# Last stage of a cross-attention and expert kernel: normalised rows formed by TensorE from centred output weights, their squares summed by TensorE, and low-half products put last in two slabs

## The chip, the cores and the metric

The kernel runs on all 8 cores of one Trainium2 chip. Each core works alone on 128 of the 1,024 rows (half a batch element); the cores do not talk to each other. The time is the device time in microseconds of the slowest core. PE is TensorE, DVE is VectorE, ACT is ScalarE, POOL is GpSimd, SP issues the large transfers.

## What is computed

Four residual steps on x (4 x 256 x 256): a one-head cross-attention, a top-2-of-8 expert network with a shared expert, a 32-head cross-attention with rotary positions, and a second top-2-of-8 expert network with a shared expert. The part that the change touches is the join of the last two:

```python
x = x + _L1_xattn_ref(_layernorm(x), ctx_1024, pos, pos, Wq, Wkv, Wout, bout)
#   inside: return attn @ Wout + bout
x = x + _L1_ffn_ref(_layernorm(x), gate_w, w1, b1, w2, b2, shared_w1, ...)
#   inside: h = gelu(x @ w1 + b1), logits = x @ gate_w, top two, y = gates * (h @ w2 + b2)
# _layernorm(x) = (x - mean) / sqrt(var + 1e-5)
```

## The kernel before

It is written out by hand, engine by engine: each engine's list of instructions stands in a block of its own (SP, POOL, PE, ACT, DVE in the file's order), and semaphores are the only link between them. Nothing reorders the work: an instruction that waits holds up everything behind it on its engine.

**Data.** 16-bit products are made in three parts: each fp32 operand is split into an fp16 high half (`_h`) and an fp16 low rest (`_l`), and high x high, high x low and low x high are accumulated. The splits are made by ACT (high) and POOL or DVE (low). PSUM is one tensor `bank` of eight banks.

**First expert stage.** `hidden0(s)` on PE makes the gate and up products of slab s (five slabs of 384 columns, the last 224). It takes three kinds of products for the gate (two chunks of 128 rows each), then the same for up; the kind that uses the low half of the weights (`hid0_l`) waits for `hid0_low[s]`. POOL makes those low halves, slab after slab (L393, L398), apart from two pieces that DVE makes (L1049). `turn0` turns the activations that DVE leaves (`act0_ready`), `down0` multiplies them by the down weights. `context_values` (the values' product of the second attention, two fp32 products of 256 columns) stands behind `hidden0(1)`.

**Second attention.** Eight groups of four heads. For each, `natural` makes logits for the row maximum (DVE, L1207), `logits` makes them turned, ACT takes the exponent, `values` multiplies by the values. DVE copies the results out of PSUM in three pieces (`take_values`, L1184; the last one is ACT's, L956); PE turns them back (`back`, L688); DVE divides by the sums (`divide`, L1192 and L1193). `back(0, ...)` of the first two groups stands on PE ahead of `logits(14)`, `logits(15)` and `values(6)`, and waits for the first `take_values`. Meanwhile POOL splits the weights of the last stage: L413, L415 (high) and L420 (low) of 128 x 1280 elements each, one behind the other, until about 58.9 us.

**The join.** `attn_turn(k)` (L694) turns half of the attention's output, ACT copies it (L959), `project(k)` (L698) multiplies by `wout`. DVE adds the residual and sums the row (L1215), makes the mean (L1218) and the centred and scaled rows (L1220). ACT squares and sums them (L962). PE turns the rows (L460), ACT and DVE split them into halves (L807, L1043), DVE makes the reciprocal root in three Newton steps (L1227, L1228).

**Last expert stage.** `hidden1(n)`, n = 0 to 6, are the products with `w1`; `factor_row()` (L753) turns the root into a row, and stands behind `hidden1(1)`. DVE multiplies by it (`normed`), ACT takes the gelu, DVE weights it with the gate (`weighted`, L1251), ACT or DVE makes the high half, POOL or DVE the low (L445), and `down1(n)` (L276 to L278 with `w_h,hid_l`) multiplies by `w2`. The products `stirred` (L454) have no result that is read.

Of the kernel before, what the change touches and what calls it, by code (L numbers as in the profile page):

```python
# [18 lines left out]
P = 128  # L19
B, S, D = 4, 256, 256  # L20
# [59 lines left out]
def xattn_moe_kernel(nc, ctx_in, tok_in, att_in, hid0_in, down0_in, w1_in, w2_in, b2_in, bout_in, out):  # L80
    with ExitStack() as ctx:
# [25 lines left out]
        stir = sb("stir", P, 512, dt=F16)  # L107
        ident16, spare, spare_v = sb("ident16", P, P, dt=F16), sb("spare", P, 4), sb("spare_v", P, 1)
# [8 lines left out]

        start, factor = sb("start", P, 1), {s: sb(f"factor_{s}", P, 1) for s in "bc"}
# [91 lines left out]

        row_psum, row_ready, hid1_psum, hid1_ready, act1T_ready, y_ready = (
# [13 lines left out]
        Y0, Y1 = bank[:, 6, 0:D], bank[:, 5, 0:D]  # L225
        ATTN_T = [bank[:, 7, 0:P], bank[:, 4, 0:P]]
# [133 lines left out]
        def _(pool):  # L360
# [11 lines left out]
            g.memset(zero[:], 0.0).then_inc(zero_set, 1)  # L372
            g.memset(comb[1][:], 2.0)
# [74 lines left out]
        def _(pe):  # L448
# [62 lines left out]
            def hidden0(s):  # L511
                if s >= 2:
                    pe.wait_ge(act0_ready, s - 1)

                kinds = [(xnT_h, hid0_h, hid0_high[s], xnT_high["b"]), (xnT_l, hid0_h, None, xnT_low["b"])]
                kinds.insert(1 if s == 0 else 2, (xnT_h, hid0_l, hid0_low[s], None))
                for w, place in enumerate((gate0_place(s), up0_place(s))):
                    for kind, (rows, weights, weights_ready, rows_ready) in enumerate(kinds):
# [10 lines left out]
                    last.then_inc(hid0_psum, 1)  # L529
                    if s == 0 and w == 0:  # L530
                        gate0()
# [44 lines left out]
            context_values(0)  # L576
            context_values(1)
# [118 lines left out]
            def project(k):  # L696
                pe.wait_ge(attnT_ready, k + 1)
                last = mm(Y1, attnT[:, k], wout[:, k], start=(k == 0), stop=(k == DC - 1))  # L698
                if k == DC - 1:
                    last.then_inc(y1_psum, 1)  # L700
# [30 lines left out]
            project(0)  # L731
            attn_turn(1)
            project(1)
# [30 lines left out]
            def down1(n):  # L764
                if n == 0:
                    pe.wait_ge(w2_low, 2)
                pe.wait_ge(act1T_high[n], 1)
# [33 lines left out]
        def _(sc):  # L801
# [155 lines left out]
            for k in range(DC):  # L957
                sc.wait_ge(attnT_psum, k + 1)
                copy(attnT[:, k], ATTN_T[k]).then_inc(attnT_ready, 1)  # L959
            act(spare[:, 3:4], spare[:, 0:1], ACT.Gelu)  # L960
            sc.wait_ge(sum_ready, 1)
            act(xnT["c"][:], xc[:], ACT.Square, scale=rstd["q"][:, 0:1], bias=less_c[:], accum_out=square_c[:]).then_inc(square_ready, 1)  # L962
            turn_high("c")
# [35 lines left out]
        def _(dve):  # L999
# [179 lines left out]
            v.tensor_tensor(xb_bout[:], xb[:], bout_s[:], ALU.add).then_inc(base_ready, 1)  # L1179
# [6 lines left out]
            def divide(piece):  # L1186
# [6 lines left out]
                v.tensor_tensor(attn[:].rearrange("p (h d) -> p h d", d=HD)[:, hs], slots[:, :, 0:HD],  # L1193
                                orec[:, hs].unsqueeze(2).to_broadcast([P, HG * len(groups), HD]), ALU.mult).then_inc(attn_ready, 1)
# [14 lines left out]
            for piece in range(len(PIECES) - 1):  # L1209
                take_values(piece)  # L1210
            for piece in range(len(PIECES)):
                divide(piece)
            dve.wait_ge(base_ready, 1)
            dve.wait_ge(y1_psum, 1)
            link(v.scalar_tensor_tensor(xc[:], Y1, 1.0, xb_bout[:], ALU.mult, ALU.add, accum_out=sum_c[:]))  # L1215


            v.tensor_scalar(less_c[:], sum_c[:], -1.0 / D, rstd["q"][:, 0:1], ALU.mult, ALU.mult).then_inc(sum_ready, 1)  # L1218
            dve.wait_ge(sum_ready, 1)
            v.tensor_scalar(xn["c"][:], xc[:], rstd["q"][:, 0:1], less_c[:, 0:1], ALU.mult, ALU.add).then_inc(xn_ready["c"], 1)  # L1220
            dve.wait_ge(square_ready, 1)
            link(v.tensor_scalar(nhalf["c"][:], square_c[:], -0.5 / D, eps_c[:, 0:1], ALU.mult, ALU.add))
# [12 lines left out]
            turn_low("c")  # L1235
# [35 lines left out]
            normed(4)  # L1271
            dve.wait_ge(rows_psum, 1)
# [10 lines left out]
            low1(6)  # L1283
            dve.wait_ge(y2_psum, 1)
# [66 lines left out]
```

## Time and profile before

| | us |
|---|---|
| time, median of 2 runs | 76.13 (76.07 to 76.19) |
| the profiled execution's own time | 75.95 |
| its span, first to last instruction, slowest core (6) | 74.0 |
| spans of all cores | 72.3 to 74.0 |
| PE busy | 64.7 (87%) |
| DVE busy | 49.7 (67%) |
| POOL busy | 49.5 (67%) |
| ACT busy | 42.8 (58%) |

The chain that ended last is 70% PE, 7% DVE, 7% ACT, 5% transfers and 4% POOL. The granted clock of TensorE is 0.999 to 1.000 on all cores. Times in the rows count from the start of the span. A busy share of an engine says only how much it had to do; whether an instruction sets the end is read from who waits for it.

### The profile page before, as it was taken

To read this page: it belongs to the slowest core of one execution; us is meant where nothing else is said; L and a number is where in the kernel's file an instruction comes from. 1 tells how busy PE (TensorE), PEld (TensorE's weight loads), DVE (VectorE), ACT (ScalarE), POOL (GpSimd) and SP (SyncE) were. 2 spreads that over 40 slices of the span, in tenths; PEclk is the share of its full clock that TensorE was granted. 3 is DMA by queue.
4 is the path that set the end of the run, shared out by engine and by line. 5 is a ranking of instruction groups with operands and counts; after the bars stand their busy time and mean duration, and the time that the engine had idled before them with its cause. 6 is when DMAs were issued, how large, how long until landed. Compare 5 with 4: busy or idle time off the path is not lost.

```text
span 74.0 us, 1593 instructions; the slowest of 8 cores (72.3 to 74.0 us)
## 1 busy us (share of the span) xinstructions
PE 64.7 (87%) x543; PEld 41.9 (57%) x543; DVE 49.7 (67%) x161; ACT 42.8 (58%) x108; POOL 49.5 (67%) x77
## 2 busy tenths in 40 slices
PE   2969989699699999999899789999999888999950
PEld 1233726246285857988583246676675435896730
DVE  2949288888696998220784798777925268879720
ACT  3902087599969832240884269767974481598400
POOL 7904742989999999993305899999999800045700
PEclk9999999999999999999999999999999999999999
DMA  0998999999999369995022240000000000000002
GB/s 9 252 178 256 269 305 335 340 317 297 372 330 302 116 173 342 344 356 225 18 53 57 68 105 14 0 0 0 9 0 0 0 0 0 9 0 0 0 0 71
DMA packets 3145, 10.22 MB, mean 138 GB/s; under 512 B 601, under 2 KB 1346, under 8 KB 3010
## 3 DMA queue, kind: packets, MB, share of 16 engines
q1 hardware_dynamic: 2994, 10.09, 44.6%
q8 instruction: 4, 0.07, 0.3%
q10 hardware_dynamic: 144, 0.04, 0.3%
q14 instruction: 3, 0.02, 0.1%
HBM read 9.47 MB, written 0.13 MB: 130 GB/s over the span
## 4 chain that ended last, share of the span: by engine, by line
PE 70%; DVE 7%; ACT 7%; DMA 5%; POOL 4%; issue 3%; DVEq 0%; ACTq 0%
PE bank L527 9%; PE bank L555 8%; PE bank L676 6%; PE bank L660 6%; DMA ctx_s<-in_ctx 5%; POOL hid_l L398 4%; PE bank L634 4%; PE bank L276 3%; PE bank L278 3%; PE bank L277 3%; PE bank L454 3%; PE bank L493 3%; PE bank L542 2%; PE bank L602 2%; PE bank L688 2%
## 5 line engine op out<-in xcount | busy, mean ns | idle before, releaser
L940 ACT ACTIVATE hid_h<-bank 128x512 f32<-128x512 f32 x16 | 9.6, 605 | 2.4 <-PE bank L660 2.3
L454 PE MATMUL bank<-stir 128*128 128x512 f16 x30 | 9.8, 438 | 1.3 <-POOL stir L370 1.3
L420 POOL TENSOR_TENSOR w_l<-w_s,w_h 128x1280 f16<-128x1280 f32 x4 | 10.5, 2620 | 0.3
L398 POOL TENSOR_TENSOR hid_l<-hid_s,hid_h 128x768 f16<-128x768 f32 (+1 forms) x6 | 9.8, 1662 | 0.3 <-ACT hid_h L818 0.3
L1207 DVE TENSOR_REDUCE qa<-bank 128x4 f16<-128x1024 f32 x7 | 8.5, 1228 | 1.3 <-PE bank L634 1.3
L445 POOL TENSOR_TENSOR hid_l<-hid_l 128x128 f16<-128x128 f32 (+1 forms) x6 | 3.3, 561 | 8.0 <-ACT hid_l L980 6.8
L555 PE MATMUL bank<-down_s,act0T 128*128 128x256 f32 (+1 forms) x28 | 6.7, 379 | 0.0
L818 ACT CAST hid_h<-hid_s 128x768 f16<-128x768 f32 (+1 forms) x8 | 5.9, 788 | 0.0
L660 PE MATMUL bank<-qmT,kz 128*128 128x128 f16 x60 | 5.2, 219 | 0.4 <-ACT qmT L934 0.3
L454 PEld LDWEIGHTS bank<-stir 128*128 128x128 f16 x30 | 3.2, 109 | 4.0 <-POOL stir L370 1.3
L660 PEld LDWEIGHTS bank<-qmT,kz 128*128 128x128 f16 x60 | 4.0, 98 | 2.3 <-ACT qmT L934 1.0
L555 PEld LDWEIGHTS bank<-down_s,act0T 128*128 128x128 f32 (+1 forms) x28 | 5.0, 190 | 0.5
L527 PE MATMUL bank<-hid_l,xnT_h_b 128*128 128x384 f16 (+1 forms) x20 | 4.6, 313 | 0.7 <-POOL hid_l L398 0.7
L676 PE MATMUL bank<-hid_h,va 128*32 128x128 f32 x128 | 5.2, 279 | 0.0
L393 POOL TENSOR_TENSOR hid_l<-hid_s,hid_h 128x384 f16<-128x384 f32 x4 | 3.6, 914 | 2.3 <-ACT hid_h L826 2.2
L527 PE MATMUL bank<-hid_h,xnT_h_b 128*128 128x384 f16 (+1 forms) x20 | 4.6, 312 | 0.1
L634 PE MATMUL bank<-kz,qT 128*128 128x512 f16 x16 | 4.6, 382 | 0.0
L527 PE MATMUL bank<-hid_h,xnT_l_b 128*128 128x384 f16 (+1 forms) x20 | 4.6, 313 | 0.0
L874 ACT ACTIVATE half<-bank,half_factor 128x384 f32<-128x384 f32 (+1 forms) x5 | 2.9, 572 | 2.7 <-PE bank L527 2.7
L1055 DVE SCALAR_TENSOR_TENSOR both<-half,bank 128x384 f32<-128x384 f32 (+1 forms) x5 | 2.6, 517 | 2.1 <-ACT half L874 2.1
L276 PE MATMUL bank<-xnT_h_c,w_h 128*128 128x128 f16 x20 | 3.6, 219 | 0.3 <-DVE xnT_l_c L1043 0.3
L415 POOL CAST w_h<-w_s 128x1280 f16<-128x1280 f32 x3 | 3.8, 1252 | 0.0
(236 smaller groups left out, 166.8 us busy)
## 6 DMA issues: line engine op xcount, KB each, us to landing
hid_s<-in_hid SPq DMA_DIRECT2D x4, 768.0 KB, 10.8
w_s<-in_w SPq DMA_DIRECT2D x2, 1280.0 KB, 25.1
down_s<-in_down SPq DMA_DIRECT2D x1, 896.0 KB, 16.5
down_s<-in_down SPq DMA_DIRECT2D x1, 768.0 KB, 15.2
att_s<-in_att SPq DMA_DIRECT2D x1, 517.0 KB, 17.5
hid_s<-in_hid SPq DMA_DIRECT2D x1, 448.0 KB, 14.4
ctx_s<-in_ctx SPq DMA_DIRECT2D x1, 257.0 KB, 4.0
att_s<-in_att SPq DMA_DIRECT2D x1, 256.0 KB, 4.8
```

Source lines behind the costliest of these rows:

```text
L276: nc.tensor.matmul(to, ah, bh, start=first, stop=False)
L398: g.tensor_tensor(hid0_l[:, part], hid0_s[:, part], hid0_h[:, part], ALU.subtract).then_inc(hid0_low[s], 1)
L420: g.tensor_tensor(rest_of, src, high, ALU.subtract).then_inc(low, 1)
L454: mm(bank[:, k, 0:512], stir[:, 0:P], stir[:], start=True, stop=True)
L527: last = mm(place, rows["b"][:, c * P:(c + 1) * P], part, start=(kind == 0 and c == 0), stop=(kind == len(kinds) - 1 and c == DC - 1))
L555: last = mm(Y0, act0T[0:m, c], down0_s[0:m, c], start=(c == 0), stop=(c == NC0 - 1))
L634: last = mm(natural_place(g)[:, 2 * k:2 * k + 2], qT1[:, g], kz[:, 2 * k:2 * k + 2, g], start=True, stop=True)
L660: last = mm(logits_place(i)[:, j, t], kz[0:deep, 2 * k + j, g, t * P:(t + 1) * P], rows, start=True, stop=True)
L676: last = mm(place[r, at:at + P], va[:, t, HG * g + j], wT[:, (2 * g + j // 2) % WRING, j % 2, t], start=(t == 0), stop=(t == KT - 1))
L818: copy(hid0_h[:, piece0(s, k)], hid0_s[:, piece0(s, k)]).then_inc(hid0_high[s], 1)
L940: act(wT[:, i % WRING].rearrange("p j t q -> p (j t q)"), logits_place(i).rearrange("p j t q -> p (j t q)"), ACT.Exp, scale=SCALE).then_in ...
L1207: v.tensor_reduce(qa[:, HG * g:HG * (g + 1), MAXROW], natural_place(g), X, ALU.max, negate=True).then_inc(nmax_ready, 1)
```

## The change

Five things are done together.

1. `Wout` is centred on DVE: each row's mean over the output columns is taken off (`wout_sum`, `wout_c`, kept in the buffers `xn_a` and `xn_b`). This stands on DVE behind the last row maximum and ahead of the first `take_values`. The residual with bias is summed at its making, centred and scaled too (`xn_c`).
2. `divide` also multiplies by the attention's row factor. PE then makes the last stage's rows already turned: `project_rows(k)` (centred weights times the turned output) plus `residual_rows` (the centred residual times the identity) in the banks where before the turned rows stood. DVE makes both halves from there. `project` itself follows on PE, and its sum with the residual (`xc`) is made later, ahead of `weighted(2)`.
3. The squares are made by ACT from the turned rows, and summed over partitions by two products with a column of ones (`square_sums`).
4. The eight `stirred` products and `turn("c")` go; `hidden1(2)` moves ahead of `factor_row()`; ACT's table load for the gelu moves behind the squares.
5. In slabs 1 and 2 of the first expert stage the products with the weights' low halves come last, and in slab 1 `context_values` stands ahead of them.

```diff
+                if s in (1, 2):
+                    order = [(0, range(2)), (1, range(2)), (0, range(2, 3)), (1, range(2, 3))]
+                    if s == 1 and n == 2:
+                        context_values(0)
+                        context_values(1)
...
-            def project(k):
+            def project_rows(k):
                 pe.wait_ge(attnT_ready, k + 1)
-                last = mm(Y1, attnT[:, k], wout[:, k], start=(k == 0), stop=(k == DC - 1))
+                pe.wait_ge(wout_ready, DC)
+                for c in range(DC):
+                    last = mm(XNT["c"][c], wout_c[k][:, c * P:(c + 1) * P], attnT[:, k], start=(k == 0), stop=(k == DC - 1))
+            def residual_rows():
+                pe.wait_ge(xn_ready["c"], 1)
+                for c in range(DC):
+                    mm(XNT["c"][c], xn["c"][:, c * P:(c + 1) * P], ident, start=False, stop=False)
+            def square_sums():
+                pe.wait_ge(sqT_ready, DC)
+                for c in range(DC):
+                    last = mm(SUM_SQ, xnT["c"][:, c * P:(c + 1) * P], ones[:], start=(c == 0), stop=(c == DC - 1))
...
-            stirred(0, 5)
-            turn("c")
-            stirred(0, 3)
             hidden1(0)
             gate1()
             hidden1(1)
+            hidden1(2)
             factor_row()
-            hidden1(2)
...
+            link(v.tensor_reduce(wout_sum[:], wout, X, ALU.add))
+            link(v.tensor_scalar(wout_sum[:], wout_sum[:], -1.0 / D, None, ALU.mult))
+            for k in range(DC):
+                v.tensor_scalar(wout_c[k][:], wout[:, k], wout_sum[:, k:k + 1], None, ALU.add).then_inc(wout_ready, 1)
+            link(v.reciprocal(std_q[:], rstd["q"][:]))
+            take_values(0)
+            v.tensor_scalar(less_c[:], sum_c[:], -1.0 / D, rstd["q"][:, 0:1], ALU.mult, ALU.mult).then_inc(sum_ready, 1)
+            dve.wait_ge(sum_ready, 1)
+            v.tensor_scalar(xn["c"][:], xb_bout[:], rstd["q"][:, 0:1], less_c[:, 0:1], ALU.mult, ALU.add).then_inc(xn_ready["c"], 1)
...
             normed(4)
+            dve.wait_ge(y1_psum, 1)
+            v.scalar_tensor_tensor(xc[:], Y1, std_q[:, 0:1], xb_bout[:], ALU.mult, ALU.add).then_inc(xc_ready, 1)
```

On DVE, from the end of the row maxima to the first division, before (L1184 is `take_values`):

```order
L1208 TENSOR_SCALAR eps_c<-rstd_q 128x1
L1184 COPY hid_h<-bank 128x512
L1184 COPY hid_h<-bank 128x256
L1192 RECIPROCAL orec<-bank 128x16
L1193 TENSOR_TENSOR hid_l<-bank,orec 128x128
```

The same place now (L1220 is `take_values`; `xn_a` and `xn_b` hold the centred weights):

```order
L1245 TENSOR_SCALAR eps_c<-rstd_q 128x1
L1248 TENSOR_REDUCE wout_sum<-att_s 128x2
L1249 TENSOR_SCALAR wout_sum<-wout_sum 128x2
L1251 TENSOR_SCALAR xn_a<-att_s,wout_sum 128x256
L1251 TENSOR_SCALAR xn_b<-att_s,wout_sum 128x256
L1252 RECIPROCAL std_q<-rstd_q 128x1
L1220 COPY hid_h<-bank 128x512
L1254 TENSOR_SCALAR less_c<-sum_c,rstd_q 128x1
L1256 TENSOR_SCALAR xn_c<-xb_bout,rstd_q,less_c 128x256
L1220 COPY hid_h<-bank 128x256
L1228 RECIPROCAL orec<-bank 128x16
```

Five instructions have come between the last row maximum and the first copy of the values, and two behind it. On PE, from the turning back of the second piece to the last stage's first product, before:

```order
L688 MATMUL bank<-tok_s,hid_h 128x128 x2
L694 MATMUL bank<-tok_s,hid_l 128x128
L688 MATMUL bank<-tok_s,hid_h 128x128 x2
L698 MATMUL bank<-att_s,hid_l 128x256
L694 MATMUL bank<-tok_s,hid_l 128x128
L698 MATMUL bank<-att_s,hid_l 128x256
L454 MATMUL bank<-stir 128x512 x5
L460 MATMUL bank<-tok_s,xn_c 128x128 x2
L454 MATMUL bank<-stir 128x512 x3
L276 MATMUL bank<-xnT_h_c,w_h 128x128
```

And now (L702 turns back, L708 turns the output, L715 is `project_rows`, L722 `residual_rows`, L726 `project`, L733 `square_sums`):

```order
L702 MATMUL bank<-tok_s,hid_h 128x128 x2
L708 MATMUL bank<-tok_s,hid_l 128x128
L702 MATMUL bank<-tok_s,hid_h 128x128 x2
L715 MATMUL bank<-hid_l,xn_a 128x128 x2
L708 MATMUL bank<-tok_s,hid_l 128x128
L722 MATMUL bank<-tok_s,xn_c 128x128 x2
L715 MATMUL bank<-hid_l,xn_b 128x128 x2
L726 MATMUL bank<-att_s,hid_l 128x256 x2
L733 MATMUL bank<-ones,xnT_c 128x1 x2
L281 MATMUL bank<-xnT_h_c,w_h 128x128
```

Behind the second turning of the output there are now eight fp32 products where there were one and the eight stirring ones with a turn of the rows.

## Rows read from the trace of the kernel before

**Rows 1.** Span and granted clock by core; here the slowest.

```profile
core 6: 74.0 us, clock 1.000
```

**Rows 2.** Chain of waits, 57 to 64 us: start us, us, what.

```profile
58.01 0.30 PE bank L694
...
58.33 0.27 ACT hid_l L959
...
58.65 0.71 PE bank L698 x2
...
61.39 0.49 DVE xnT_l_c L1043 x2
...
63.15 0.32 PE bank L753
```

**Rows 3.** Timeline, 51 to 57 us: start us, us, engine, line, operation.

```profile
51.49 1.23 DVE L1207 TENSOR_REDUCE qa<-bank 128x4 f16<-128x1024 f32 x1 [0.38 <-PE bank L634]
...
52.39 2.62 POOL L420 TENSOR_TENSOR w_l<-w_s,w_h 128x1280 f16<-128x1280 f32 x1
...
52.87 0.69 DVE L1184 COPY hid_h<-bank 128x512 f32<-128x512 f32 x1
...
54.00 0.44 PE L688 MATMUL bank<-tok_s,hid_h 128*128 128x128 f32 x2
...
54.95 1.25 POOL L415 CAST w_h<-w_s 128x1280 f16<-128x1280 f32 x1
...
56.28 2.61 POOL L420 TENSOR_TENSOR w_l<-w_s,w_h 128x1280 f16<-128x1280 f32 x1
```

**Rows 4.** Groups by form on DVE, 13 to 74 us: busy us, mean ns.

```profile
L1201 DVE TENSOR_REDUCE qa<-bank 128x2 f16<-128x512 f32 x2 | 1.3, 692 | 1.3 <-PE bank L634 1.3
...
L1192 DVE RECIPROCAL orec<-bank 128x8 f32<-128x8 f32 x2 | 0.4, 208 | 0.5 <-PE bank L688 0.4
...
L1167 DVE TENSOR_SCALAR xn_q<-xb,less_q 128x256 f32<-128x256 f32 x1 | 0.4, 354 | 0.0
```

**Rows 5.** Timeline of POOL and DVE, 22 to 27 us.

```profile
22.79 1.65 POOL L398 TENSOR_TENSOR hid_l<-hid_s,hid_h 128x768 f16<-128x768 f32 x1
...
23.53 1.73 DVE L1049 TENSOR_TENSOR hid_l<-hid_s,hid_h 128x768 f16<-128x768 f32 x1 [0.58 <-ACT hid_h L818]
...
24.42 1.73 POOL L398 TENSOR_TENSOR hid_l<-hid_s,hid_h 128x448 f16<-128x448 f32 x1
...
25.18 1.45 DVE L1049 TENSOR_TENSOR hid_l<-hid_s,hid_h 128x448 f16<-128x448 f32 x1
```

**Rows 6.** Timeline of core 3, POOL and DVE, 7 to 9 us.

```profile
7.41 0.21 POOL L386 TENSOR_SCALAR series<-series 128x24 f32<-128x24 f32 x1
...
7.97 0.34 DVE L1034 TENSOR_SCALAR xn_a<-tok_s,mv_a 128x256 f32<-128x256 f32 x1
8.03 0.35 POOL L386 TENSOR_SCALAR series<-series 128x24 f32<-128x24 f32 x1
```

**Rows 7.** Timeline of PE, two waits in the first expert stage.

```profile
19.69 0.50 PE L527 MATMUL bank<-hid_l,xnT_h_b 128*128 128x384 f16 x2 [0.74 <-POOL hid_l L398]
...
28.05 0.31 PEld L542 LDWEIGHTS bank<-tok_s,act 128*128 128x128 f32 x3 [0.49 <-DVE act L1155]
```

**Rows 8.** Six fp32 products (timeline); three fp32 products of 256 columns (chain).

```profile
37.01 1.60 PE L602 MATMUL bank<-att_s,xnT_q 128*128 128x64 f32 x12 [0.20 <-ACT xnT_q L823]
...
24.70 1.30 PE bank L555 x6
```

**Rows 9.** Timeline, 60 to 71 us, the last expert stage.

```profile
60.91 0.21 DVE L1222 TENSOR_SCALAR nhalf_c<-square_c,eps_c 128x1 f32<-128x1 f32 x1 [0.32 <-ACT xnT_c L962]
...
66.43 0.42 DVE L1251 SCALAR_TENSOR_TENSOR hid_l<-hid_h,bank 128x256 f32<-128x256 f32 x1 [0.39 <-PE bank L760]
...
69.12 1.13 POOL L445 TENSOR_TENSOR hid_l<-hid_l 128x256 f16<-128x256 f32 x2 [0.29 <-ACT hid_l L980]
...
69.97 0.27 PE L276 MATMUL bank<-w_h,hid_l 128*128 128x256 f16 x1
```

More of the change, by code:

```diff
@@ L516, in hidden0 @@
                 kinds.insert(1 if s == 0 else 2, (xnT_h, hid0_l, hid0_low[s], None))
-                for w, place in enumerate((gate0_place(s), up0_place(s))):
-                    for kind, (rows, weights, weights_ready, rows_ready) in enumerate(kinds):
+                places = (gate0_place(s), up0_place(s))
+                order = [(w, kinds_of) for w in range(2) for kinds_of in (range(3),)]
+                if s in (1, 2):
+                    order = [(0, range(2)), (1, range(2)), (0, range(2, 3)), (1, range(2, 3))]
+                for n, (w, kinds_of) in enumerate(order):
+                    place = places[w]
+                    if s == 1 and n == 2:
+                        context_values(0)
+                        context_values(1)
+                    for kind in kinds_of:
+                        rows, weights, weights_ready, rows_ready = kinds[kind]
                         for c in range(DC):
@@ L528, in hidden0 @@
                                       stop=(kind == len(kinds) - 1 and c == DC - 1))
-                    last.then_inc(hid0_psum, 1)
+                    if kinds_of[-1] == len(kinds) - 1:
+                        last.then_inc(hid0_psum, 1)
                     if s == 0 and w == 0:
@@ L730, in _ @@
             back(2, PIECES[2][0])
-            project(0)
+            project_rows(0)
             attn_turn(1)
-            project(1)
+            residual_rows()
+            project_rows(1)
+            project()
+            square_sums()
             def hidden1(n):
@@ L1208, in _ @@
             link(v.tensor_scalar(eps_c[:], rstd["q"][:], rstd["q"][:, 0:1], -0.5 * EPS, ALU.mult, ALU.mult))
-            for piece in range(len(PIECES) - 1):
+            dve.wait_ge(att_loaded, 16)
+            dve.wait_ge(base_ready, 1)
+            link(v.tensor_reduce(wout_sum[:], wout, X, ALU.add))
+            link(v.tensor_scalar(wout_sum[:], wout_sum[:], -1.0 / D, None, ALU.mult))
+            for k in range(DC):
+                v.tensor_scalar(wout_c[k][:], wout[:, k], wout_sum[:, k:k + 1], None, ALU.add).then_inc(wout_ready, 1)
[4 more added lines that the diff above has]
+            v.tensor_scalar(xn["c"][:], xb_bout[:], rstd["q"][:, 0:1], less_c[:, 0:1], ALU.mult, ALU.add).then_inc(xn_ready["c"], 1)
+            for piece in range(1, len(PIECES) - 1):
                 take_values(piece)
@@ L1212, in _ @@
                 divide(piece)
[L1213 to L1222, printed above, removed]
+            for c in range(DC):
+                cols = slice(c * P, (c + 1) * P)
+                dve.wait_ge(xcT_psum, c + 1)
+                if c == 1:
+                    dve.wait_ge(sqT_ready, 1)
+                v.tensor_copy(xnT_h["c"][:, cols], XNT["c"][c]).then_inc(xnT_high["c"], 1)
+                dve.wait_ge(xnT_high["c"], c + 1)
+                v.tensor_tensor(xnT_l["c"][:, cols], XNT["c"][c], xnT_h["c"][:, cols], ALU.subtract).then_inc(xnT_low["c"], 1)
+            dve.wait_ge(sq_psum, 1)
+            link(v.tensor_scalar(nhalf["c"][:], SUM_SQ, -0.5 / D, eps_c[:, 0:1], ALU.mult, ALU.add))
             guess_root("c", factor["c"])
@@ L1283, in _ @@
             low1(6)
+            dve.wait_ge(xc_ready, 1)
             dve.wait_ge(y2_psum, 1)
```

37 lines of the change are left out of this document (24 added, 13 removed).

## The prediction

> **What bounds the kernel now.** I read the spans of the cores first: core 6 is the slowest with 74.0 us and a granted clock of 1.000 [rows 1], so neither a slow core nor the clock is in question, and the rest is read on core 6. Then the chain of waits. It is PE nearly throughout; the places where another engine holds PE are what a change can win. The largest is the join of attention and last expert stage: PE turns the second half of the output at 58.01 (call this moment T), ACT copies it at 58.33, PE projects at 58.65, DVE and ACT make sum, mean, squares and halves until 61.88, and the root is ready for its turn only at 63.15 [rows 2]. That is 5.14 us from T in which PE does little that counts. Third, the timeline just ahead of it, to see which engines have room for the work that the change moves there: DVE ends its last row maximum at 52.72 and copies the values at 52.87, PE turns them back at 54.00, and POOL is in the middle of long splits of 2.62, 1.25 and 2.61 us [rows 3]. Fourth, the end: PE's product at 69.97 begins 0.18 us after POOL's low half (69.12, the first of two, 0.67 of the 1.13 us) [rows 9]. So the last stage is held by the chain of DVE, ACT and POOL, not by PE's count of products.
>
> **Part 1, the low halves last in two slabs: 0.** PE waits 0.74 us for POOL's low halves before 19.69 [rows 7]. Now it has eight products and the values' product to do meanwhile, and could be about 0.5 us ahead afterwards. But the next wait ends elsewhere: the turn at 28.05 waits for DVE's activation [rows 7], and DVE is there because its two splits end at 26.63 (25.18 + 1.45) [rows 5]. The first of them, ready at 23.53, stands behind POOL's piece that runs from 22.79 to 24.44; readier by half a microsecond it would be behind the same piece. So the 0.5 us is lost at that turn. Value taken 0; bounds 0 and -0.5.
>
> **Part 2, centring on DVE ahead of the values' copy: +3.4.** First without any meeting with POOL. The sum over 512 columns costs 0.69 by the row maximum over 512 columns (692 ns), two subtractions with a pointer 0.35 each (354 ns) overlapping by about 0.1, the reciprocal 0.2 (208 ns), the small scaling 0.15 to 0.2 [rows 4]. From 52.87 this ends at 54.55; the values' copy of 0.69 ends at 55.25. PE wanted it at 54.00, and `logits(14)`, `logits(15)`, `values(6)`, `values(7)` and all that leads to T stand behind that wait, none of it doable by another engine first. That is +1.2 (1.25, of which a little is PE's own start).
>
> Now POOL. The rows show that DVE and POOL instructions can exclude each other. DVE's split of 768 columns, issued at 23.53, ends at 25.26: it runs only once POOL's piece has ended at 24.44. POOL's next, 448 columns, takes 1.73 us where its share of 1.65 us is 0.96: it runs behind DVE. DVE's second, issued at 25.18, ends 0.48 us behind POOL's 26.15 [rows 5]. They alternate, each waiting for the other's whole instruction. Those DVE splits read two tensors. A subtraction with a pointer, SBUF to SBUF, 128 x 256, meets POOL as well: on core 3 POOL's small step takes 0.35 us instead of 0.21 when it is issued 0.06 us behind such an instruction [rows 6]. The two centring instructions are exactly this form. So I place them in POOL's schedule [rows 3]: the sum ends at 53.56, the small scaling at 53.75, the first subtraction is issued at 53.8 and gets through at 55.01 (52.39 + 2.62), ending about 55.15. POOL's cast, due at 54.95, goes next for 1.25 us, to 56.4. The second subtraction ends at 56.55, the reciprocal at 56.75, the values' copy at 57.45. Against 54.00 PE is 3.4 us late. The centred residual `xn_c` then waits for POOL's last split, to about 59.2, and the second copy of values ends at 59.65; PE wants that only behind `values(7)`, at about 59.9, so it costs nothing (without that cover, some 0.5). The bounds are 1.2, no meeting, and 6.1, in which the small scaling meets POOL too (rival 1).
>
> The Trainium skill (page SBUF — State Buffer, section Who interferes with whom) has it that copies, casts and tensor_scalar in a two-port mode take a port pair that VectorE shares with GpSimd, that whoever issues first keeps it for the whole instruction, and that tensor_reduce never does. The trace agrees for the subtraction (0.35 against 0.21 us).
>
> **Part 3, the join itself: -0.64.** Six fp32 products with 128 x 128 weights take 1.60 us, 0.267 each, and three of 256 columns 1.30, 0.433 each [rows 8]. From T on PE: turn 0.12, residual rows 0.53, until T + 0.65, when ACT's copy (end 58.60, T + 0.59) has landed as well [rows 2]; rows of the second half 0.53, T + 1.2; project 0.87, T + 2.07; square sums 0.53, T + 2.6. DVE's halves (four instructions of about 0.25) end near T + 2.2, ACT's squares (0.3 each, the copy's 0.27 being the nearest row) at T + 1.97; both are hidden behind `project`. So the first product of the last stage starts at T + 2.6 where DVE's halves ended at T + 3.87 before. The root, however: its first step comes at T + 2.75 instead of T + 2.90 [rows 9], and the 0.49 us of low halves [rows 2] no longer stand between it and the Newton steps. 0.15 + 0.49 = 0.64. PE has `hidden1(0)` to `hidden1(2)` done at T + 4.1 and waits for the root until T + 4.5; what it gained beyond 0.64 it spends waiting, since the end hangs on the element chain [rows 9]. The added `xc` (0.42) fills the 0.39 us that DVE sat idle for the weight rows at 66.43 [rows 9]; with the rows earlier it is DVE's turn that decides, and that is counted in the 0.64. The longer `divide` and `xb_bout` cost 0.1 at most, beside others' work. ACT's table load has over 1 us of room before the root's row. Bounds -0.3 and -1.1.
>
> **The sum.** 74.0 + 0 + 3.4 - 0.64 = 76.8 us of span. The profiled execution took 75.95, 1.95 beyond its span, which gives 78.7; the median is 0.18 above the profiled one, so on the median's scale 78.9.
>
> **The rivals.**
>
> *1. The small scaling waits too: 81.6.* `wout_sum` (128 x 2) is also a tensor_scalar from SBUF to SBUF. If it needs POOL to be out of the way it runs at 55.01, the first subtraction only behind the cast, at 56.3, and the second behind the whole next split, at 59.05; the copy of the values ends at 60.15, 6.1 us late. 76.13 + 6.1 - 0.64 = 81.6. No row shows an instruction of so few columns beside a busy POOL in a form that could tell. By the page's section named above any tensor_scalar with an even count would take the pair, which is this case.
>
> *2. No meeting with POOL: 76.7.* If the subtractions slip past POOL, +1.2 - 0.64 = +0.56. For it speaks only that the meetings in the rows are of few forms; against it core 3's row.
>
> *3. Faster: 74.7 or less.* If PE's head start carries to the end (the first products 1.3 earlier, `hidden1(2)` with its 0.66 in the wait for the root) and the 0.5 of part 1 survives, the join gives 2.4 to 2.6, and with +1.2 for an undisturbed centring the time is 74.7 to 74.9; it is over 2% faster once the centring costs less than 1.1. Against it: the wait at 69.97, and the 0.69 + 0.69 us alone that must run between 52.87 and 54.00.
>
> *4. The granted clock falls.* PE's wait of 3.4 to 6.1 us is longer than any it has now, and the stirring products are gone. The clock stood at 1.000 in all of the execution before [rows 1], so there is no row of its price here; if the 2.8 us of PE work from the wait to T ran at 1.2 instead of 2.4 GHz, up to 2 us would come on top: 80.9 or 83.6.
>
> **How the numbers follow.** Likeliest, 78.9: 0.40 (its own range 78.2 to 79.6). Rival 1: 0.33. Rival 4 on top of either: 0.07. Rival 2: 0.13. Rival 3: 0.05, and 0.02 for anything else without a change. The range from 76.6 to 83.6 leaves out rival 3 and the far ends. A change of 2%, 1.5 us, is about what a measurement of this kernel can tell from none. Slower by over 2%: 0.40 + 0.33 + 0.07 = 0.80; within: 0.15; faster: 0.05.
>
> **What would show it.** In the profile after: two DVE subtractions into `xn_a` and `xn_b` that last far beyond 0.35 us and end just behind POOL's splits; PE idle ahead of the first turning back, 3.4 us (6.1 by rival 1, with `wout_sum` itself long; 1.2 by rival 2); the turn at 28.05 no earlier; T to the root's turn 4.5 instead of 5.14. The prediction is wrong if those subtractions last 0.35 us, or if PE's products of the last stage end by more than 0.64 nearer to T.

## The result and the profile after

| | before | changed |
|---|---|---|
| time, median (us) | 76.67 (10 runs, 75.67 to 81.48) | 83.28 (11 runs, 82.47 to 84.84) |
| ratio, with its 95% interval | | 1.092 (1.086 to 1.098) |
| the profiled execution's own time | 75.95 | 83.46 |
| its span, slowest core | 74.0 (core 6) | 81.7 (core 1) |
| granted clock by core | 0.999 to 1.000 | 0.936 to 0.958 |
| PE busy | 64.7 (87%) | 67.4 (83%) |
| DVE busy | 49.7 (67%) | 57.1 (70%) |

The changed kernel is 9% slower. The medians here take in every run, while a ratio leaves out those in which the chip was in a slower state, so a ratio is not the quotient of two medians. The forecast was 78.9 us (3.6% slower); the time lies inside the range of 76.6 to 83.6, at its far end, where rival 1 and rival 4 stood together.

The page of the changed kernel shows both causes at once: the granted clock by slice (each digit 2.04 us), and one group with 5.8 us of idle time before it (columns: busy us, mean ns, idle before and what ended it).

```profile
PEclk9999999999999999999999999999755599999999
...
L702 PE MATMUL bank<-tok_s,hid_h 128*128 128x128 f32 x8 | 2.7, 435 | 5.8 <-DVE hid_h L1220 5.8
```

PE waited 5.8 us for the first copy of the values (`take_values`, L1220), and TensorE's clock stood lower in the slices from about 57 to 65 us.

What DVE did in that wait is in its timeline (start us, us, engine, line, operation); these are the rows that answer to [rows 3]:

```profile
51.55 1.23 DVE L1244 TENSOR_REDUCE qa<-bank 128x4 f16<-128x1024 f32 x1 [0.39 <-PE bank L648]
52.69 0.20 DVE L1245 TENSOR_SCALAR eps_c<-rstd_q 128x1 f32<-128x1 f32 x1
52.93 0.69 DVE L1248 TENSOR_REDUCE wout_sum<-att_s 128x2 f32<-128x512 f32 x1
53.65 1.44 DVE L1249 TENSOR_SCALAR wout_sum<-wout_sum 128x2 f32<-128x2 f32 x1
55.13 1.28 DVE L1251 TENSOR_SCALAR xn_a<-att_s,wout_sum 128x256 f32<-128x256 f32 x1
56.33 2.76 DVE L1251 TENSOR_SCALAR xn_b<-att_s,wout_sum 128x256 f32<-128x256 f32 x1
...
59.20 0.69 DVE L1220 COPY hid_h<-bank 128x512 f32<-128x512 f32 x1
```

And POOL's, in the same stretch:

```profile
52.45 2.62 POOL L426 TENSOR_TENSOR w_l<-w_s,w_h 128x1280 f16<-128x1280 f32 x1
55.01 1.25 POOL L421 CAST w_h<-w_s 128x1280 f16<-128x1280 f32 x1
56.34 2.60 POOL L426 TENSOR_TENSOR w_l<-w_s,w_h 128x1280 f16<-128x1280 f32 x1
```

Three DVE instructions end 0.02 to 0.15 us behind the ends of three POOL instructions: the scaling of two columns at 55.09 (POOL 55.07), the first subtraction at 56.41 (POOL 56.26), the second at 59.09 (POOL 58.94). The sum (TENSOR_REDUCE) and the 128x1 step before it run beside the same split at their own durations.

On PE (timeline) the first turning back starts here, for 54.00 in [rows 3]:

```profile
59.94 0.69 PE L702 MATMUL bank<-tok_s,hid_h 128*128 128x128 f32 x2 [5.81 <-DVE hid_h L1220]
```

A measure that no shift at the start touches: from the end of the last row maximum to this instruction it was 1.28 us before (52.72 to 54.00) and is 7.16 now (52.78 to 59.94). So PE is 5.88 us late. I use this figure, "late by", for every experiment. It is 5.86 to 5.91 on all eight cores.

The clock, from the windows of one us (window, its length, then busy share and count of PE, PEld, DVE, ACT and POOL, then the granted clock, and last two columns on transfers; PEld is TensorE's loading of weights):

```profile
58.00:59.00 1.00, 0.00 (x0) 0.00 (x0) 1.00 (x1) 0.00 (x0) 0.94 (x1) 0.67 0.00 0
...
64.00:65.00 1.00, 1.00 (x9) 0.87 (x5) 0.21 (x1) 0.37 (x1) 0.00 (x0) 0.50 0.00 0
65.00:66.00 1.00, 1.00 (x7) 0.56 (x6) 0.78 (x3) 0.27 (x1) 0.00 (x0) 0.92 0.00 0
```

The clock was at 1.00 (2.4 GHz) until 58, fell to 0.50 (1.2 GHz) while PE was idle, and came back only at about 65.2, after five us of full work: the shares of 0.67 and 0.92 put the fall at about 58.3, so it stood at half for some 6.8 us. So all but the last us of PE's work from the wait's end to T ran at half clock. T, the second turn of the output, starts at 66.03 in the chain of waits: 6.09 us behind the wait's end, where it was 4.01 before (54.00 to 58.01). That is 2.08 us.

From T on, the chain of waits (start us, us, what) and the root's turn in the timeline of PE:

```profile
66.03 0.26 PE bank L708
...
68.86 0.23 DVE nhalf_c L1272
```

```profile
70.67 0.32 PE L790 MATMUL bank<-tok_s,factor_c 128*128 128x128 f32 x1 [0.33 <-DVE factor_c L1278]
```

The root's turn stands at T + 4.64 where it stood at T + 5.14 [rows 2]: 0.50 gained. The last addition of the kernel starts at 79.06, T + 13.03; before it started at 71.47, T + 13.46: 0.43 gained at the end.

The sum on the profiled executions: 5.88 late, 2.08 for the clock, 0.43 gained, 7.5 in all, against 81.7 - 74.0 = 7.7 of span. The stretch behind the last row maximum can be read on every core: from the end of the last row maximum to the last addition, before took 18.74 to 18.76 us on its eight cores and the changed kernel 26.13 to 26.54, 7.4 to 7.8 more. I call it "the late stretch" below.

### The profile page after: what moved, and what is told of

The parts are those of the page before. It is cut to its first block, busy times and chain, and to the rows that moved or that the text cites. A ratio compares the mean times of both kernels' runs of the same rounds, so it can differ in the third digit from the quotient of the medians.

```text
span 81.7 us, 1616 instructions; the slowest of 8 cores (79.3 to 81.7 us)
## 1 busy us (share of the span) xinstructions
PE 67.4 (83%) x549; PEld 44.5 (54%) x549; DVE 57.1 (70%) x168; ACT 42.2 (52%) x106; POOL 49.4 (60%) x78
## 4 chain that ended last, share of the span: by engine, by line
PE 48%; DVE 27%; ACT 10%; issue 7%; DMA 5%; POOL 1%; DVEq 0%; ACTq 0%
PE bank L571 6%; PE bank L690 5%; DMA ctx_s<-in_ctx 5%; PE bank L674 4%; PE bank L648 4%; DVE hid_l L1085 4%; ACT hid_h L853 3%; PE bank L460 3%; DVE xn_b L1251 3%; DVE act L1191 3%; PE bank L702 3%; PE bank L499 3%; DVE hid_h L1293 2%; PE bank L616 2%; DVE both L1091 2%
## 5 line engine op out<-in xcount | busy, mean ns | idle before, releaser
L460 PE MATMUL bank<-stir 128*128 128x512 f16 x22 | 8.2, 482 | 1.3 <-POOL stir L375 1.3
L702 PE MATMUL bank<-tok_s,hid_h 128*128 128x128 f32 x8 | 2.7, 435 | 5.8 <-DVE hid_h L1220 5.8
L690 PE MATMUL bank<-hid_h,va 128*32 128x128 f32 x128 | 6.0, 314 | 0.0
L674 PE MATMUL bank<-qmT,kz 128*128 128x128 f16 x60 | 5.7, 232 | 0.4 <-ACT qmT L969 0.3
L702 PEld LDWEIGHTS bank<-tok_s,hid_h 128*128 128x128 f32 x8 | 1.2, 204 | 6.9 <-DVE hid_h L1220 6.1
L460 PEld LDWEIGHTS bank<-stir 128*128 128x128 f16 x22 | 2.4, 116 | 3.5 <-issue 1.4
L690 PEld LDWEIGHTS bank<-hid_h,va 128*32 128x32 f32 x128 | 3.5, 121 | 1.2 <-issue 0.5
```

Source lines behind the costliest of these rows:

```text
L460: mm(bank[:, k, 0:512], stir[:, 0:P], stir[:], start=True, stop=True)
L674: last = mm(logits_place(i)[:, j, t], kz[0:deep, 2 * k + j, g, t * P:(t + 1) * P], rows, start=True, stop=True)
L690: last = mm(place[r, at:at + P], va[:, t, HG * g + j], wT[:, (2 * g + j // 2) % WRING, j % 2, t], start=(t == 0), stop=(t == KT - 1))
L702: last = tr(place[:, n * P:(n + 1) * P], oT[:, g], ident)
```

## The experiments

The theory after the result: the loss is the four centring instructions alone, because the scaling of two columns and both subtractions wait for whole instructions of POOL, and the clock's fall follows from PE's wait. The rivals: that the join's new products, or the reordered low halves, take part in it; that DVE's own new work would cost most of it without POOL; and that the clock is slow for another reason than the wait. "After" below is the changed kernel; before's late stretch is 18.75 us.

| kernel | late by (us) | late stretch by core (us) | clock by core | median of all runs (us) | ratio to before (95%) |
|---|---|---|---|---|---|
| after | 5.88 | 26.13 to 26.54 | 0.936 to 0.958 | 83.28 | 1.092 (1.086 to 1.098) |
| before with the centring alone | 5.66 | 25.82 to 26.51 | 0.954 to 0.958 | 83.42 | 1.111 (1.101 to 1.121) |
| before with the low halves last alone | | 18.75 to 18.76 | 1.000 | 75.9 | 1.000 (0.991 to 1.008) |
| after, scaling column by column | 3.27 | 22.60 to 23.69 | 0.956 to 0.978 | 80.11 | 1.052 (1.039 to 1.064) |
| the same, subtractions of 255 + 1 columns | 3.4 | 22.76 to 23.94 | 0.956 to 0.978 | 80.84 | |
| after, with stirring products in the wait | 6.09 | 24.28 to 24.50 | 0.990 to 1.000 | 82.1 | 1.074 (1.063 to 1.086) |
| after, POOL's splits held back | 1.26 | 19.67 to 19.68 | 0.995 to 1.000 | 76.76 | 1.006 (0.998 to 1.014) |
| after, centring early | 0.00 | 18.40 to 18.42 | 0.996 to 1.000 | 75.67 | 0.997 (0.993 to 1.001) |
| the same once more | | 18.40 to 18.43 | 0.999 to 1.000 | 75.22 | 0.982 (0.973 to 0.991) |
| centring early, `project` later | | 18.57 to 18.59 | 0.998 to 1.000 | 75.7 | 1.000 (0.992 to 1.008) |

**The centring alone, in the kernel before.** Nothing reads its results; the kernel computes what it did.

```diff
             link(v.tensor_scalar(eps_c[:], rstd["q"][:], rstd["q"][:, 0:1], -0.5 * EPS, ALU.mult, ALU.mult))
+            dve.wait_ge(att_loaded, 16)
+            link(v.tensor_reduce(wout_sum[:], wout, X, ALU.add))
+            link(v.tensor_scalar(wout_sum[:], wout_sum[:], -1.0 / D, None, ALU.mult))
+            for k in range(DC):
+                v.tensor_scalar((xn["a"], xn["b"])[k][:], wout[:, k], wout_sum[:, k:k + 1], None, ALU.add)
```

> The kernel before with nothing but the four centring instructions (sum, scaling, two subtractions) put on DVE ahead of the first copy of the values; their results are not used. Theory: the whole loss of the change comes from these: PE waits 5.7 to 5.9 us, the clock falls, and as the gain of the join (0.4) is missing the time is 83.5 to 84 us, ratio 1.095 to 1.105. Rival (a good part of the loss is in the new join or in the missing stirring products): 81 us or less.

Measured: 83.42 us, as slow as the whole change. Its timeline of DVE, and the clock on its page:

```profile
53.57 1.42 DVE L1212 TENSOR_SCALAR wout_sum<-wout_sum 128x2 f32<-128x2 f32 x1
55.02 1.28 DVE L1214 TENSOR_SCALAR xn_a<-att_s,wout_sum 128x256 f32<-128x256 f32 x1
56.23 2.77 DVE L1214 TENSOR_SCALAR xn_b<-att_s,wout_sum 128x256 f32<-128x256 f32 x1
```

```profile
PEclk9999999999999999999999999999655699999999
```

And PE's first turning back (timeline):

```profile
59.64 0.69 PE L689 MATMUL bank<-tok_s,hid_h 128*128 128x128 f32 x2 [5.60 <-DVE hid_h L1185]
```

The three durations are those of after within 0.02 us, and the clock falls at the same place, with the eight stirring products and the turn of the rows still in the program. PE is late by 5.66 (52.70 to 59.64, less 1.28), the reciprocal's 0.2 less than in after, and its T comes 6.04 us behind the wait's end instead of 4.01 (65.68 in its chain). So four instructions whose own durations add up to some 1.6 us explain all of the loss, and taking the stirring products away is no part of it.

**The low halves last alone, in the kernel before.** Part 5 of the change, as it stands there; its core:

```diff
+                if s in (1, 2):
+                    order = [(0, range(2)), (1, range(2)), (0, range(2, 3)), (1, range(2, 3))]
...
             hidden0(1)
-            context_values(0)
-            context_values(1)
```

> The kernel before with only the first expert stage changed: in slabs 1 and 2 the products with the low halves last, and in slab 1 the values' product ahead of them. Theory (part 1 of the prediction): PE is ahead by about 0.5 us after slab 2, and loses it at the turn of the third slab, which waits for DVE (28.05 before), since DVE's split stands behind the same piece of POOL whether it is issued at 22.9 or 23.5. Time unchanged within 0.2 us, ratio 0.998 to 1.002. Rival: the 0.5 us is kept, ratio 0.993.

Measured: 75.9 us, a ratio of 1.000 (0.991 to 1.008). The interval by itself would leave room for the 0.5 us; the late stretch, 18.75 to 18.76 on all cores, and the rows ahead of it are sharper. Timeline of this kernel, PE and DVE:

```profile
20.30 0.55 PE L552 MATMUL bank<-tok_s,act 128*128 128x128 f32 x3 [0.52 <-DVE act L1163]
21.53 3.78 DVE L1057 TENSOR_TENSOR hid_l<-hid_s,hid_h 128x768 f16<-128x768 f32 x2
26.73 0.55 PE L552 MATMUL bank<-tok_s,act 128*128 128x128 f32 x3 [0.36 <-DVE act L1163]
```

DVE's two splits end at 25.31 and the turn stands 1.42 us behind, as before (26.63 and 28.05): value 0, and the named turn is no earlier. The prediction overlooked that PE loses the first part of its start sooner, at the turn of slab 0, where it now waits 0.52 us for DVE and did not wait before.

**The scaling column by column.** The same arithmetic in two instructions of 128x1 instead of one of 128x2.

```diff
-            link(v.tensor_scalar(wout_sum[:], wout_sum[:], -1.0 / D, None, ALU.mult))
+            for k in range(DC):
+                link(v.tensor_scalar(wout_sum[:, k:k + 1], wout_sum[:, k:k + 1], -1.0 / D, None, ALU.mult))
```

> The changed kernel with the small scaling of wout_sum written as two instructions of one column each instead of one of two columns; nothing else. Theory: an instruction of an even number of columns from SBUF to SBUF waits for POOL's running split, one of a single column does not. Then both scalings last 0.2 us, the first subtraction gets through behind the split (about 55.1 us on the trace's clock), the second behind the cast (56.5), and the values' copy starts at 56.8 instead of 59.2: PE waits about 3.5 us instead of 5.9. The time is 79 us if the granted clock holds, 81 if it falls as well; the ratio to before 1.035 to 1.06. Rival (every small DVE instruction from SBUF waits for POOL): the scalings last over 1 us and the time stays at 83.

Measured: 80.11 us. Timeline of DVE and of POOL:

```profile
52.76 0.34 DVE L1250 TENSOR_SCALAR wout_sum<-wout_sum 128x1 f32<-128x1 f32 x2
53.14 1.20 DVE L1252 TENSOR_SCALAR xn_a<-att_s,wout_sum 128x256 f32<-128x256 f32 x1
54.26 1.33 DVE L1252 TENSOR_SCALAR xn_b<-att_s,wout_sum 128x256 f32<-128x256 f32 x1
```

```profile
51.56 2.62 POOL L426 TENSOR_TENSOR w_l<-w_s,w_h 128x1280 f16<-128x1280 f32 x1
54.13 1.31 POOL L421 CAST w_h<-w_s 128x1280 f16<-128x1280 f32 x1
```

Two instructions of one column take 0.34 us together in the middle of the same POOL split that held the one of two columns for 1.44. PE's turning back and T are these (timeline):

```profile
56.44 0.44 PE L702 MATMUL bank<-tok_s,hid_h 128*128 128x128 f32 x2 [3.19 <-DVE hid_h L1220]
...
61.52 0.33 PE L708 MATMUL bank<-tok_s,hid_l 128*128 128x128 f32 x1
```

The first subtraction is then the one that this split holds (it ends 0.16 behind 54.18), the second waits for the cast, and the third split (from 55.52) holds nothing that PE needs. Late by 3.27 us (from 51.89 to 56.44, 4.55, less 1.28). This is the forecast's own case of 3.4, made real. But the clock fell here too, which the forecast had not counted in its likeliest case. Windows of this kernel:

```profile
57.00:58.00 1.00, 1.00 (x23) 0.58 (x20) 1.00 (x1) 0.86 (x2) 1.00 (x1) 0.82 0.00 0
58.00:59.00 1.00, 1.00 (x13) 0.64 (x15) 0.91 (x4) 0.22 (x1) 0.14 (x1) 0.50 0.00 0
```

It fell at about 57.6, after a wait of 3.19 us, when PE was back at work since 56.44. From the wait's end to T's start in the timeline it took 5.08 us where before took 3.97 (54.00 to 57.97), 1.11 more. The late stretch is 22.73 us on this core, 3.98 above before, which is a ratio of 1.052; measured 1.052. The other cores have the same wait (late by 3.24 to 3.44) but paid 1.06 to 2.10 us for the clock.

**An odd number of columns.** The kernel above with each subtraction as one of 255 columns and one of a single column.

```diff
-                v.tensor_scalar(wout_c[k][:], wout[:, k], wout_sum[:, k:k + 1], None, ALU.add).then_inc(wout_ready, 1)
+                v.tensor_scalar(wout_c[k][:, 0:D - 1], wout[:, k, 0:D - 1], wout_sum[:, k:k + 1], None, ALU.add)
+                v.tensor_scalar(wout_c[k][:, D - 1:D], wout[:, k, D - 1:D], wout_sum[:, k:k + 1], None, ALU.add).then_inc(wout_ready, 1)
```

> The changed kernel with the scaling column by column and each subtraction split into 255 columns and 1 column, so that no instruction of the centring has an even number of columns. Theory: none of them waits for POOL. The subtraction of 255 columns takes about 0.45 us instead of 0.35, the centring ends near 55.2, the copy of the values starts near 55.3, PE waits 2 us and the clock holds: 77.5 to 78 us, ratio 1.02. Rival (it is the form, tensor_scalar from SBUF to SBUF, whatever its width, that waits for POOL): the 255-column pieces last 1.2 and 2.7 us and the time stays above 81.

My theory fell. Timeline of DVE:

```profile
53.88 1.18 DVE L1252 TENSOR_SCALAR xn_a<-att_s,wout_sum 128x255 f32<-128x255 f32 x1
54.98 0.20 DVE L1253 TENSOR_SCALAR xn_a<-att_s,wout_sum 128x1 f32<-128x1 f32 x1
55.11 1.21 DVE L1252 TENSOR_SCALAR xn_b<-att_s,wout_sum 128x255 f32<-128x255 f32 x1
```

An odd count waits like an even one (1.18 and 1.21 us where 256 columns alone take 0.35); the single column takes 0.20 us. The comparison gave no ratio for this kernel, and I read nothing from its time; the durations of DVE's instructions are what it was run for. The Trainium skill (page VectorE: DVE Perf Modes, section Mode 2×_2P) lets a tensor_scalar take both port pairs when its outermost dimension larger than one is even, or odd and equal in source and destination. A row of 255 to 255 columns meets that and a single column has no such dimension; the trace agrees on both. So the "even count" of rival 1 is narrower than that condition, which is why my theory fell.

**Stirring products in the wait.** After, with 26 products of 512 columns without a read result on PE behind the last row maximum.

```diff
                 if g == G - 2:
+                    pe.wait_ge(nmax_ready, G + 1)
+                    stirred(3, 26)
                     back(0, PIECES[0][0][:2])
```

> The changed kernel with 26 products without a use (128x512, 0.216 us each, 5.6 us together) on PE ahead of the first turning back, in the place where PE waits for DVE. Theory: the granted clock fell to half because PE stood idle for 5.9 us, and that cost 2.1 us between the wait and the second turn of the output (6.09 us against 4.01). With PE at work the clock stays at 1.0 and the time is 81.2 us, ratio 1.065. Rival (the clock has no part, the stretch is longer for another reason): 83 us or more, since the products are extra work.

Measured: 82.1 us, granted clock 0.990 to 1.000. The page's clock:

```profile
PEclk9999999999999999999999999999999999999998
```

And the chain of waits from the wait's end to T:

```profile
58.76 0.44 PE bank L702 x2
...
59.64 0.57 PE bank L690 x16
...
62.79 0.33 PE bank L708
```

The same sixteen products in the chain of waits of after:

```profile
61.48 1.01 PE bank L690 x16
```

The same instructions keep PE just as long (late by 6.09 us), the clock stays, and from the wait's end to T it takes 4.03 us instead of 6.09: sixteen values products 0.57 instead of 1.01, two turning back 0.37 instead of 0.62. So the fall of the clock costs 2.06 us on this core and hangs on PE's idling, not on something else in the change. On all eight cores the late stretch is 24.28 to 24.50 us instead of 26.13 to 26.54. The medians differ less, by 1.2 (83.28 and 82.1, from separate comparisons), and the ratios by 0.018 with intervals that nearly touch; the ratio of 1.074 is also above the 1.065 that I expected. Part of that shows behind the last addition: the transfer of the output took 3.0 us from issue to landing in this trace and 1.8 in after. Why it did is open.

**POOL's splits held back.** After, with POOL waiting for the centred weights before the splits for the down weights.

```diff
             for n in range(len(splits)):
+                if n == DC:
+                    pool.wait_ge(wout_ready, DC)
                 high_part(n)
                 low_part(n)
```

> The changed kernel, in which POOL begins the splits of w2 only when DVE has centred Wout (one wait more on POOL); all else is as in the change. Theory: without a POOL instruction beside it the centring costs its own time alone: small scaling 0.15 to 0.2, subtractions 0.35 each, values' copy 1.2 to 1.3 us late instead of 5.9, and the granted clock stays at 1.0. The splits end near 62.5, before they are needed near 66. Time 76.1 + 1.25 - 0.4 = 77.0 us, ratio 1.01. Rival (the centring is slow by itself, its operands' layout or something else than POOL): the subtractions stay above 1 us and the time above 80; or POOL's late splits become the new bound: above 78 with the clock at 1.0.

Measured: 76.76 us, a ratio of 1.006 (0.998 to 1.014). Timeline of DVE with POOL idle:

```profile
52.40 0.17 DVE L1251 TENSOR_SCALAR wout_sum<-wout_sum 128x2 f32<-128x2 f32 x1
52.60 0.35 DVE L1253 TENSOR_SCALAR xn_a<-att_s,wout_sum 128x256 f32<-128x256 f32 x1
52.87 0.35 DVE L1253 TENSOR_SCALAR xn_b<-att_s,wout_sum 128x256 f32<-128x256 f32 x1
```

Same place, same instructions, 0.17 + 0.35 + 0.35 us instead of 1.44 + 1.28 + 2.76. Late by 1.26 us (51.53 to 54.07, 2.54, less 1.28): the forecast's lower bound of 1.2 for Part 2, and what DVE's own work costs. The other 4.6 us of the 5.88 is waiting for POOL. The late stretch is 19.67 us, 0.92 above before; that is 1.2%, within the interval of the ratio. POOL stood idle for 3.8 us for it and ended its last split at 61.1 instead of 58.9, and PE's waits have none for it.

**The centring early.** After, with the four instructions on DVE where it waits for `y0_psum` in any case; the reciprocal `std_q` goes behind `xn_c`.

```diff
+            dve.wait_ge(att_loaded, 16)
+            link(v.tensor_reduce(wout_sum[:], wout, X, ALU.add))
+            link(v.tensor_scalar(wout_sum[:], wout_sum[:], -1.0 / D, None, ALU.mult))
+            for k in range(DC):
+                v.tensor_scalar(wout_c[k][:], wout[:, k], wout_sum[:, k:k + 1], None, ALU.add).then_inc(wout_ready, 1)
             dve.wait_ge(y0_psum, 1)
...
-            link(v.tensor_reduce(wout_sum[:], wout, X, ALU.add))
-            link(v.tensor_scalar(wout_sum[:], wout_sum[:], -1.0 / D, None, ALU.mult))
-            for k in range(DC):
-                v.tensor_scalar(wout_c[k][:], wout[:, k], wout_sum[:, k:k + 1], None, ALU.add).then_inc(wout_ready, 1)
```

> The changed kernel with the centring of Wout (sum, scaling, two subtractions) moved on DVE to just ahead of the wait for the first expert stage's output, where DVE sat idle for 3.2 us (31.9 to 35.1), and the reciprocal std_q behind the centred residual; the join on TensorE stays as in the change. Theory: the whole loss comes from the place of the centring; there it meets only POOL's short steps of 0.45 to 0.67 us, the values' copy starts at 52.9 again, the clock holds, and what is left is the join's own gain of 0.4 to 0.6 us: 75.6 us, ratio 0.993. Rival (the join itself or the missing stirring products cost time): 76.5 us or more, with a granted clock below 1.0 in the last stage.

Measured: 75.67 us, a ratio of 0.997 (0.993 to 1.001). Its timeline of DVE, at 32 us and at the copy of the values, and of PE at the turning back and the root's turn:

```profile
32.81 0.34 DVE L1198 TENSOR_SCALAR wout_sum<-wout_sum 128x2 f32<-128x2 f32 x1
33.18 0.84 DVE L1200 TENSOR_SCALAR xn_a<-att_s,wout_sum 128x256 f32<-128x256 f32 x1
...
53.19 0.69 DVE L1225 COPY hid_h<-bank 128x512 f32<-128x512 f32 x1
...
54.04 1.43 DVE L1255 TENSOR_SCALAR xn_c<-xb_bout,rstd_q,less_c 128x256 f32<-128x256 f32 x1
```

```profile
54.32 0.44 PE L702 MATMUL bank<-tok_s,hid_h 128*128 128x128 f32 x2
...
63.05 0.32 PE L790 MATMUL bank<-tok_s,factor_c 128*128 128x128 f32 x1 [0.33 <-DVE factor_c L1278]
```

And the join in its chain of waits, from T to the root's first step, and the last addition:

```profile
58.35 0.33 PE bank L708
...
59.75 0.86 PE bank L726 x4
...
60.63 0.59 PE bank L733 x4
...
61.25 0.23 DVE nhalf_c L1272
...
71.45 0.42 DVE hid_l L1337
```

POOL is at work at 32 us as well, but in short pieces (0.67 us for the one at 33.20): the longest meeting costs 0.5 us (0.84 instead of 0.35), and DVE has that time: it still waits 1.12 us for PE afterwards. At 54.04 `xn_c` still waits over a us for POOL and delays nothing on PE. Not late at all (53.04 to 54.32 is 1.28). So the join can be read here at the full clock: T is 58.35, the root's turn T + 4.70.

**The same once more, and one with `project` later.** In the second, PE's `project()` moves from ahead of the sums of squares to behind the root's turn.

```diff
             project_rows(1)
-            project()
             square_sums()
...
             factor_row()
+            project()
```

> The kernel with its centring put early once more, over five rounds, beside the one above. If the join's half microsecond is a real gain of the span (T+4.70 against T+5.14 to root's turn), the ratio to the kernel before is 0.994 to 0.997 again; if what was measured before (0.9974) was chance, or is given back later in the tail, it is 1.000.

> The kernel with its centring put early (ahead of the wait for y0's bank), and on TensorE the project step moved from ahead of the sums of squares to behind the factor's turn. Theory: the square sums then start about 0.1 us earlier behind T, root's turn comes at T+4.6 instead of T+4.70, and nothing else waits for project's rows by then: 0.1 us less than with the centring early alone, a ratio of about 0.995 to the kernel before. Rival: what project feeds comes late by its place behind the root, so that TensorE idles for it in the low halves: 0.5 to 1.0 us more, a ratio of 1.005 to 1.01.

Measured: the centring early gives 75.22 us and a ratio of 0.982 (0.973 to 0.991) this time, neither of the two outcomes that I expected. It rests on three of its six runs; the medians of all runs, 75.22 and 76.06, give 0.989. The two intervals reach from nothing to 2.7% and do not meet, so the times alone do not settle the gain. The traces do for everything behind the last row maximum: the late stretch is 18.40 to 18.43 us on all sixteen cores of the two runs and 18.74 to 18.76 on the eight of before, a gain of 0.34 us (0.45%). What varies is when that stretch starts, 50.9 to 53.1 us from core to core in these traces, and the slowest core is one that starts late. With `project` later: 75.7 us, 1.000 (0.992 to 1.008), and a late stretch of 18.57 to 18.59, 0.17 longer than without. The gain of 0.1 us that I expected from it is not there, and its trace says why. Timeline of PE:

```profile
60.28 0.47 PE L733 MATMUL bank<-ones,xnT_c 128*128 128x1 f32 x3 [0.89 <-ACT xnT_c L998]
```

With nothing ahead of them the sums start at T + 2.28 (T is 58.00), exactly where they started with `project` ahead (60.63 - 58.35 = 2.28). PE now waits 0.89 us for ACT's second square (59.86 to 60.14), which the program lets start only when DVE has made its last low half (`xnT_low`). So `project` fills a wait that is there anyway.

## Why the prediction was wrong

**What bounds the kernel.** Right. The join is held by the chain of DVE, ACT and PE, and the place ahead of it was the danger: the two places that the prediction named are where all the difference arose.

**Part 1, value 0.** Right in value: the late stretch with that part alone is that of before, and the turn at 28.05 is no earlier. The reason given for that turn holds too, but PE's head start is in part gone before it, at the turn of slab 0.

**Part 2, +3.4.** This step failed. It put "the small scaling at 53.75" and "the first subtraction is issued at 53.8 and gets through at 55.01". The scaling itself waited for POOL's split, until 55.09. Each following instruction moved by one place in POOL's row, so the second subtraction met the third split, of 2.60 us, and not the cast of 1.25. Rival 1 had this schedule with 6.1 us; measured 5.88. The mechanism of the step (DVE and POOL exclude each other, one whole instruction at a time) was right and so was its schedule, given its premise: with the scaling made to slip past, PE is late by 3.27. Its lower bound of 1.2, DVE's own work, measured 1.26, and the small scaling, for which [rows 4] have no row, took 0.17 with POOL idle, as put. The premise had no row behind it, and the prediction gives no reason for setting it at 0.40 against rival 1's 0.33. The page SBUF — State Buffer of the Trainium skill (section Who interferes with whom) says that the one that comes second blocks fully until the other's instruction ends, and that the order of issue decides this and not the operation's shape. The trace agrees: two columns waited 1.44 us, 256 columns 1.28 and 2.76.

**The clock, rival 4, +2.** Its price came out right (up to 2 us; 2.08 measured in after, 2.06 between it and the kernel with stirring products), in part by luck: the working has 2.8 us of PE work from the wait to T, and in before's chain PE is at work for all of the 4.01; that it was stretched by half only, since the clock was back for the last us and the groups did not take twice as long, made up for it. Its chance of 0.07 was too low. The forecast took a fall as unlikely although its own likeliest case had PE idle for over 3 us, and in before's trace no wait of PE behind its first instruction is longer than 0.74 us. With 3.19 us of waiting it fell as well, for 1.1 us on the slowest core. So even with the right premise on the scaling the forecast would have been about 1.2 us low: its case measured 1.052 where 78.9 to 76.13 is 1.036. With both put in as measured the sum stands: 76.13 + 5.88 + 2.08 - 0.43 = 83.7 on the scale of the median of before, and the ratio of 1.092 on the same scale gives 83.2.

**Part 3, -0.64.** Right in kind, too large by 0.20 us. The root's turn is at T + 4.70 at full clock instead of T + 4.5: 0.44 gained. Of its two terms the 0.49 for the low halves came nearly whole: from the root's first step to its turn it takes 1.80 us (61.25 to 63.05) where it took 2.24 (60.91 [rows 9] to 63.15 [rows 2]). The 0.15 did not come: that first step is at T + 2.90 (61.25 - 58.35), as before. The working had `project` done at T + 2.07; it is done at T + 2.26 (60.61), as the turn alone takes 0.33 where 0.12 was put, and the sums take 0.59 instead of 0.53. Moving `project` away does not help, as ACT's second square waits for DVE's last low half and ends at T + 2.14, not T + 1.97. Most of what was gained arrives at the end: the last addition is at T + 13.10 instead of T + 13.46.

**The rivals.** 1 and 4 together are what happened. 2 fell (three instructions waited); its price is what the kernel with POOL held back shows: 0.56 forecast, 0.92 by the late stretch, 0.5 by its ratio of 1.006. 3 wanted 2.4 to 2.6 us from the join and the first stage, a ratio of 0.97 once the centring costs nothing; with the centring early the ratios are 0.982 and 0.997 and the late stretch gains 0.34 us.

## What to carry to other kernels

Before an instruction is put on VectorE ahead of something that TensorE waits for, lay it beside GpSimd's row. In these traces each tensor_scalar from SBUF to SBUF with 2, 255 or 256 columns beside GpSimd's splits and casts cost what was left of GpSimd's current instruction, and the next one the whole of GpSimd's next, however short it was itself. Such work belongs where GpSimd's instructions are short or its engine idle, or where VectorE waits anyway; the same four instructions made TensorE 5.7 us late in one place and cost nothing 20 us earlier. And where a change makes TensorE wait this long, the lower clock behind the wait belongs into the likeliest case: here it added 1.1 to 2.1 us by core behind a wait of 3.2, 1.9 to 2.4 behind one of 5.8, and nothing behind one of 1.2.

## What the runs showed of the hardware

- Beside GpSimd's split a tensor_scalar of 128x2 took 1.44, 1.42 and 1.64 us, and 0.17 with GpSimd idle; one of 128x1 at the same place took 0.17 to 0.20. With 255 columns it waited as with 256. The sum (tensor_reduce of 128x512) took 0.69 us beside the split and without it.
- The clock fell after 5.8 us and also after 3.2 us of waiting of TensorE, in the second case over a us after work had begun again, and stood at half for 6.8 and 3.4 us in the two traces shown, though TensorE was fully busy for the last 5.2 us of the first and all of the second.
- The lower clock stretched PE's work between the wait and T from 4.01 to 6.09 us on the slowest core, by half and not to the double: groups that ran wholly at half clock took 1.7 to 1.9 times as long, and the last us before T was at nearly the full clock again.
